# Thirty-two row-maximum sets moved from the front of an attention kernel into its first slots

**Profile.** How to read it: one execution, slowest core, us unless ns; L and a number is a source line. 1 busy time by engine, 2 the same in 40 slices (tenths; PEclk the granted TensorE clock), 3 DMA queues, 4 the chain that set the end, 5 groups by cost and what they waited for, 6 DMA issues and landing times.

```text
span 1646.3 us, 67790 instructions
## 1 busy us (share of the span) xinstructions
PE 1522.9 (93%) x28642; PEld 1186.6 (72%) x28642; DVE 1226.3 (74%) x3510; ACT 1111.0 (67%) x2053; POOL 483.3 (29%) x678
## 2 busy tenths in 40 slices
PE   5889999999999999999999999999999999889982
PEld 2347777777777777777777877787778676559982
DVE  7996667787878887888787878877885354636885
ACT  4437767777777777768776878687866774328771
POOL 4532030313131313140404040404010112562556
PEclk9899999999999999999999999999999999989996
DMA  3467657765455445445545554545324734225541
GB/s 84 142 195 212 151 140 176 187 166 152 103 139 115 133 111 133 112 128 127 143 88 147 113 146 79 153 110 153 56 72 109 219 91 112 79 98 139 165 142 36
DMA packets 489135, 212.10 MB, mean 129 GB/s; under 512 B 330663, under 2 KB 462436, under 8 KB 488832
## 3 DMA queue, kind: packets, MB, share of 16 engines
q1 hardware_dynamic: 474112, 165.75, 41.1%
q0 software_dynamic: 14720, 42.03, 7.5%
HBM read 105.73 MB, written 102.85 MB: 127 GB/s over the span
## 4 chain that ended last, share of the span: by engine, by line
PE 65%; DVE 18%; issue 5%; SPq 4%; DMA 3%; ACT 2%; POOL 2%; another core or an unknown queue 1%; POOLq 0%; ACTq 0%; DVEq 0%
PE pv L891 12%; DVE mx L1405 10%; PE mix L846 10%; PE sc L869 7%; PE rel L898 7%; PE sc L871 6%; PE mix L848 5%; PE sc L863 4%; PE sc L1054 3%; PE pv L1061 1%; PE rel L1000 1%; PE rel L1054 1%; DMA qm_d<-ks 1%; ACT w L1146 1%
## 5 line engine op out<-in xcount | busy, mean ns | idle before, releaser
L1146 ACT ACTIVATE w<-sc,escale 128x512 f32<-128x512 f32 x1024 | 683.5, 688 | 313.7 <-PE sc L871 181.1
L1405 DVE TENSOR_REDUCE mx<-mix 128x1 f32<-128x512 f32 x960 | 643.5, 684 | 195.4 <-PE mix L848 185.1
L846 PE MATMUL mix<-WE 128*32 128x512 f16 (+1 forms) x1968 | 390.2, 394 | 26.4 <-DVE mx L1405 13.1
L891 PE MATMUL pv<-w,shared_part 128*9 128x128 f32 x8192 | 372.1, 273 | 3.8 <-issue 3.6
L869 PEld LDWEIGHTS sc<-shared_part,Wt 96*128 96x128 f16 x5120 | 220.6, 97 | 86.1 <-issue 35.1
L848 PE MATMUL mix<-Wn,WE 128*32 128x350 f16 (+41 forms) x1968 | 277.8, 281 | 1.7 <-issue 1.7
L869 PE MATMUL sc<-shared_part,Wt 96*128 96x64 f16 x5120 | 259.4, 192 | 8.3 <-issue 4.0
L898 PE MATMUL rel<-w,shared_part 128*32 128x128 f32 x5120 | 258.4, 273 | 1.8 <-issue 1.8
L891 PEld LDWEIGHTS pv<-w,shared_part 128*9 128x9 f32 x8192 | 203.5, 90 | 73.9 <-issue 48.3
L871 PE MATMUL sc<-shared_part 104*128 104x128 f16 x2560 | 247.9, 218 | 0.6 <-issue 0.4
L1131 ACT ACTIVATE WE<-qp,hmask 128x256 f16<-128x256 f16 x500 | 215.6, 499 | 20.0 <-PE sc L848 20.0
(11 more groups left out here) (266 smaller groups left out, 1968.1 us busy)
## 6 DMA issues: line engine op xcount, KB each, us to landing
qm_d<-ks POOLq DMA_DIRECT2D x48, 512.0 KB, 4.6
shared_part<-qm_d SPq DMA_DIRECT2D x32, 768.0 KB
kt_d<-ks SPq DMA_DIRECT2D x48, 256.0 KB
shared_part<-kt_d SPq DMA_DIRECT2D x128, 96.0 KB
xs_d<-zrow SPq DMA_DIRECT2D x5, 2056.0 KB, 11.2
vs_d<-vst SPq DMA_DIRECT2D x16, 576.0 KB
shared_part<-vs_d SPq DMA_DIRECT2D x32, 288.0 KB
orl_d<-rel_s SPq DMA_DIRECT2D x512, 8.0 KB
```

Source lines behind the costliest of these rows:

```text
L846: nc.tensor.matmul(nat[rows, :], lq[:, rows], kn[b2][:, at:at + S], start=True, stop=False, skip_group_check=True)
L891: mm = nc.tensor.matmul(pv[b2][32 * g:32 * g + 9, P * hh:P * hh + P], VC[j][:, b2, 0 if near else 1, h, :], wt[:, :, b2, h, :], start=(j = ...
L1146: nc.scalar.activation(weights, products, ACT.Exp, scale=escale[:, 0:1]).then_inc(s["exp_done"], 1)
L1405: nc.vector.tensor_reduce(mx[:, k:k + 1], nat[:], AX.X, ALU.max).then_inc(s["mx_done"], 1)
```

**Starting point.**

| what | value |
|---|---|
| time, median of 3 runs | 1649.18 us (1648.82 to 1650.87) |
| the profiled execution | 1648.37 us, span 1646.3 us |
| TensorE matmuls busy | 1522.9 us (93%) |
| VectorE busy | 1226.3 us (74%) |
| ScalarE busy | 1111.0 us (67%) |
| GpSimd busy | 483.3 us (29%) |
| row-maximum reductions on shared banks (L1405) | 960, 684 ns each |
| mean granted TensorE clock | 0.976 |

**Task.**

```python
content = jnp.einsum('bhqd,bhkd->bhqk', q, k)
relative = jnp.einsum('bhqd,qkd->bhqk', q, rpk)      # rpk = rel_k[clip(key - query, -128, 128) + 128]
scores = (content + relative) / jnp.sqrt(jnp.float32(hd))
w = jax.nn.softmax(scores, axis=-1)
out = jnp.einsum('bhqk,bhkd->bhqd', w, v) + jnp.einsum('bhqk,qkd->bhqd', w, rpv)
...
x = x + _layernorm(_L0_attn_ref(_layernorm(x, axis=-1), ...), axis=-1)
x = x + _layernorm(_L0_ffn_ref(_layernorm(x, axis=-1), ...), axis=-1)
```

**Modification.** The first pair keeps 96 sets (of 128) in front of the first turn. Its last 32 are made in slots 0 to 15 of the first turn, two a slot. Slots 16 to 31 make two sets a slot as well, for the next pair, so that from slot 32 on the sets stand where they stood before. The masked copies for the next pair's first half move from the front into slots 0 to 7, two heads a slot, and those for its second half from slots 1 to 16 into slots 16 to 23. Two stores of maxima move to slots 9 and 17, and one load of queries from slot 3 to slot 17. The order of the shared banks is now worked out for each turn.

```diff
+    def sets_in(i, slot):
+
+        if i == 0 and slot < LATE_SETS:
+            return 2 * slot - LATE_SETS, 2 * slot + 1 - LATE_SETS
+        return (slot,)
...
@@ SyncE, in a turn
+                if i == 0 and slot in (9, 17):
+                    store_max(0, 1, 2 + slot // 16)
...
-                    if slot == 3:
+                    if slot == (17 if i == 0 else 3):
                         load_qn(i + 1, 0, 1)
...
-                    if slot % 16 == 1 and slot > 1:
+                    if slot == 25 if i == 0 and slot < 32 else slot % 16 == 1 and slot > 1:
                         store_max(i + 1, (slot // 16 - 1) // NT, (slot // 16 - 1) % NT)
@@ SyncE, in front of the turns
         store_q(1, 0)
-        store_max(0, 1, 2)
         store_kv(1, 0)
-        store_max(0, 1, 3)
         turns(sp, turn)
@@ TensorE
                 if nxt:
-                    wait_for_bank(pe, ("row max", slot), i, prev, nxt, nxt2)
-                    natural(i + 1, slot // 64, slot % 64, bank("row max", slot), abs(slot // 32 - slot // 8 % 4) > 1)
+                    for m in sets_in(i, slot):
+                        wait_for_bank(pe, ("row max", m), i, prev, nxt, nxt2)
+                        natural(i + 1 + m // 128, m // 64 % 2, m % 64, bank(i, "row max", m), abs(slot // 32 - slot // 8 % 4) > 1)
...
-        for k in range(128):
+        for k in range(128 - LATE_SETS):
...
-        pe.wait_ge(s["mx_done"], 128)
+        pe.wait_ge(s["mx_done"], 128 - LATE_SETS)
@@ ScalarE
                 for earlier in due:
+                    if i == 0 and earlier < 32:
+                        pair = earlier % LATE_HALF
+                        if pair < H // 2:
+                            by_head(1, 0, earlier // LATE_HALF, (2 * pair, 2 * pair + 1))
+                        continue
...
-        by_head(1, 0, 0, range(H))
@@ VectorE
                 if nxt:
-                    row_max(i + 1, slot // 64, slot % 64, bank("row max", slot))
+                    for m in sets_in(i, slot):
+                        row_max(i + 1 + m // 128, m // 64 % 2, m % 64, bank(i, "row max", m))
...
-        for k in range(128):
+        for k in range(128 - LATE_SETS):
...
+LATE_SETS = 32
+LATE_HALF = LATE_SETS // 2
```

More of the change, by code:

```diff
@@ L345, in slots_together, with jobs_of, bank @@
         return 4 if nxt and abs(slot // 32 - slot // 8 % 4) <= 1 else 2
[L347 to L360, removed]
+    def sets_in(i, slot):
+        if i == 0 and slot < LATE_SETS:
+            return 2 * slot - LATE_SETS, 2 * slot + 1 - LATE_SETS
+        return (slot,)
+    def jobs_of(i):
+        jobs = []
+        for slot in range(SLOTS):
+            jobs += [("row max", m) for m in sets_in(i, slot)]
+            for half in range(2):
+                if slot - 64 * half in PREPARE_PE:
+                    jobs.append(("prepare", half, PREPARE_PE[slot - 64 * half]))
+            for half in range(2):
+                if slot - FINISH[half] in FINISH_PE[half]:
+                    jobs.append(("finish", half, FINISH_PE[half][slot - FINISH[half]]))
+        assert len(jobs) % 2 == 0
+        return jobs
+    shared = [jobs_of(i) for i in range(NP)]
+    place = [{job: n for n, job in enumerate(jobs)} for jobs in shared]
+    def bank(i, *job):
+        return mix[place[i][job] % 2]
     def finishing(slot, i, prev):
@@ L369, in wait_for_bank @@
     def wait_for_bank(pe, job, i, prev, nxt, nxt2):
-        n, turns_back = place[job] - 2, 0
+        n, turns_back = place[i][job] - 2, 0
         while True:
             if n < 0:
-                if isinstance(i, int) and i == 0:
+                if i == 0:
                     return
-                n, turns_back = n + len(shared), 1
+                n, turns_back = n + len(shared[i - 1]), 1
                 nxt, nxt2 = True, nxt
-                prev = not isinstance(i, int) or i > 1
-            what, turn = shared[n], i - turns_back
+                prev = i > 1
+            what, turn = shared[i - turns_back][n], i - turns_back
             if what[0] == "row max" and nxt:
@@ L935, in turn @@
                         wait_for_bank(pe, job, i, prev, nxt, nxt2)
-                        prep(i + 1 + half, 1 - half, job[2], bank(*job))
+                        prep(i + 1 + half, 1 - half, job[2], bank(i, *job))
                 together = slots_together(slot, nxt)
@@ L948, in turn @@
                         wait_for_bank(pe, job, i, prev, nxt, nxt2)
-                        finish(i - half, half, job[2], bank(*job))
+                        finish(i - half, half, job[2], bank(i, *job))
         def prologue(n, b2, step, mix):
@@ L1178, in turn @@
                         step = prep_at[slot - 64 * half]
-                        prep(i + 1 + half, 1 - half, step, bank("prepare", half, min(step, 2)))
+                        prep(i + 1 + half, 1 - half, step, bank(i, "prepare", half, min(step, 2)))
                 due = (slot,)
@@ L1193, in turn @@
                     if (prev or half == 0) and slot - FINISH[half] in finish_at[half]:
-                        finish(i - half, half, finish_at[half][slot - FINISH[half]], bank("finish", half, 1))
+                        finish(i - half, half, finish_at[half][slot - FINISH[half]], bank(i, "finish", half, 1))
         prep(0, 0, 1, mix[0])
@@ L1610, in turn @@
                 if nxt:
-                    row_max(i + 1, slot // 64, slot % 64, bank("row max", slot))
+                    for m in sets_in(i, slot):
+                        row_max(i + 1 + m // 128, m // 64 % 2, m % 64, bank(i, "row max", m))
                 for half in range(2):
                     if (nxt2 if half else nxt) and slot - 64 * half in prep_at[half]:
-                        prep(i + 1 + half, 1 - half, prep_at[half][slot - 64 * half], bank("prepare", half, 3))
+                        prep(i + 1 + half, 1 - half, prep_at[half][slot - 64 * half], bank(i, "prepare", half, 3))
                 for n, half, since in finishing(slot, i, prev):
@@ L1620, in turn @@
                         step = steps[since]
-                        finish(n, half, step, bank("finish", half, 0 if step == 6 else 2))
+                        finish(n, half, step, bank(i, "finish", half, 0 if step == 6 else 2))
                     for at, part in place_at[half]:
                         if since == at:
-                            place_tokens(n, half, part, bank("finish", half, 3))
-        for k in range(128):
+                            place_tokens(n, half, part, bank(i, "finish", half, 3))
+        for k in range(128 - LATE_SETS):
             row_max(0, k // 64, k % 64, (*mix, *sc)[k % 4])
@@ L1647, in _ @@
             if since >= SLOTS - FINISH[0]:
-                place_tokens(last, 0, part, bank("finish", 0, 3))
+                place_tokens(last, 0, part, bank(last, "finish", 0, 3))
                 if part in hidden_at:
```

**Effect.** Run time stayed within half a per cent, up by 0.4%.

The changed kernel takes 1656.95 us in the median of 26 runs, the kernel before 1650.21 us in 26 runs beside them. The ratio is 1.004, with a 95% interval of 1.0024 to 1.0056: slower by 0.4%, about 6.7 us. The profiled execution has a span of 1653.6 us (1646.3 before).

What follows compares the result with a forecast made beforehand. VectorE was taken to bound the front, and three nearly full engines with two shared banks slots 0 to 31; 15 us gained less 10 given back saves 5, so 1644 us, range 1637.5 to 1650.5.

Steps and rivals of the forecast that it cites:

- The start, 15 us earlier: Front: leaving 32 sets out removes at most 19.6 us; with transfers landing near 102.5 us, the first turn starts about 15 earlier.
- The new wait in front: Ahead of the first turn: a wait for the first tile's keys and values, expected to land near 102.5 us.
- The sums of VectorE and ScalarE: Slots 0 to 31: 32 sets add 22 us to VectorE, about 46 in all; 16 mask copies add 8 to ScalarE's 30.77.
- The sum of TensorE: Slots 0 to 31: 32 sets at 0.31 us add 10 us to 37.14, about 47 us.
- The slots, 50 us: First turn, slots 0 to 31: imperfectly fed engines and two shared banks make them take 50 us, 10 more than before.
- ScalarE's copies: Slots 0 to 7 and 16 to 23 pay for two mask copies a slot; 16 copies of 0.5 us add 8 us.
- The other side: Slots 0 to 31: engines take turns instead of overlapping; slots take 59 us, kernel ends at 1653 us; slower given 0.07.
- The banks' half: Slots 0 to 31: the claim that engines take turns through the two shared banks, part of the 59 us case.
- the ScalarE half: Slots 0 to 31: the claim that engines take turns through ScalarE's queue order, part of the 59 us case.
- Behind slot 32: From slot 32 to the end of the kernel: nothing changes.

**Why the prediction was wrong.**

The prediction was 1644 us, 5 us faster, with a range up to 1650.5 us. The changed kernel is 6.7 us slower than the kernel before and lies outside the range.

**Main cause.** The first 32 slots of the first turn take 60.2 us instead of 40.6. They give back 19.6 us for a start that is 13.35 us earlier, and 19.6 - 13.35 gives the 6.2 us by which slot 32 is late. The cause is the doubled sets. With the 32 moved sets left out altogether, and the mask copies where they stood before, the start was as early and the slots took 42.4 us; with the doubled sets kept and the copies spread out they took 60.1 us. More than half of what the doubled sets cost, 10.5 of 17.8 us (60.2 - 42.4), is in the two halves of a set (its matmuls and its reduction): with the reductions over 128 of 512 columns the slots took 54.0 us, with matmuls of 64 columns as well 49.6 us. The other 7.2 us are not divided. That the halves cost so much because they alternate through two banks is read from the waits and not shown by an experiment: VectorE waited 18.2 us for TensorE (7.1 us of it before the first set), TensorE's weight loads waited 14.2 us for VectorE, and a round of two slots (a reduction of 0.70 us, the refilling of two banks, values, scores, and the next reduction) took 2.97 us; no run gave the slots more banks.

**The start, 15 us earlier: right but for 1.65 us.** It was 13.35 us. VectorE ended the front at 98.66 us, and the last transfer of the first tile landed at 103.72 us where 102.5 us was estimated. The new wait in front was forecast and is there, 8.82 us of idle TensorE.

**The sums of VectorE and ScalarE: right.** VectorE was forecast at about 46 us and was busy for 45.6 us; ScalarE at 39 us, and it was 37.7 us. The sum of TensorE was not right, and it belongs to the next point.

**The slots, 50 us: the step that failed.** The prediction took the fullest engine's sum, 47 us on TensorE (37 us before, and 32 sets of 0.31 us), added 3 us for imperfect feeding, and so sized the give-back at 10 us; it was 19.6 us. Both terms were too small. TensorE was busy for 55.2 us of 60.5 (by rows whose ends are modelled), 18.1 us more than before, or 0.56 us for each set added, and it stood still for the other 5.3 us. The 0.31 us was read from the start of a set to the start of what followed it, in an unbroken stream of matmuls. A set that stood between two waits for VectorE held TensorE for 0.55 us, as the timeline of the changed kernel has it (150.00 to 150.55, the next set at 150.60):

```profile
150.00 0.44 PE L856 MATMUL mix<-WE 128*32 128x512 f16 x4
...
150.27 0.28 PE L858 MATMUL mix<-Wn,WE 128*32 128x254 f16 x4
...
150.60 0.15 PEld L856 LDWEIGHTS mix<-WE 128*32 128x32 f16 x4 [0.38 <-DVE mx L1420]
```

How much of the 18.1 us is due to such waits, no run separates: with the reductions cut short the weight loads waited only 2.7 us for VectorE, and TensorE was still busy for 50.7 us of 55.

In the front the same sets came every 0.6 us on four banks, with TensorE doing little else, and VectorE was busy for 23.86 us of the 24 from 93 to 117 us in the kernel before. In the slots two banks hold only two sets, and TensorE does them in a fixed order with values and scores between. VectorE was nearly full from 109 to 124 us (4.5 to 4.9 of each 5 us), ran dry most in slots 8 to 23 (busy for 22.1 us of 31.5), and was busy for 10.32 us of the last 12.5; for those last 8 slots, which took 8.5 us before the change, two reductions a slot are by themselves more than the old time. The Trainium skill, page "Perfetto Trace Analysis", section "Optimization Strategy", reads a gap that repeats on the engine that should be saturated as a sign that there may not be enough room for the next tile; the repeated gaps in front of the reductions (1.87 and 2.65 us where the values of four slots stand between, 0.32 us where those of two do) fit that, but no run here gave the sets more room.

**ScalarE's copies: no gain from spreading them.** The prediction let slots 0 to 7 and 16 to 23 pay for the bunched copies. With 16 of them back in the front and the others one a slot over slots 16 to 31, the 32 slots took 60.1 us, unchanged: what slots 0 to 7 gained, slots 8 to 15 lost, and slots 16 to 23 took 16.17 us where they had taken 16.16. ScalarE was full from 139 to 149 us of the changed kernel all the same, so it stands close behind: with both halves of the sets cut short those 8 slots still took 14.93 us (10.61 before the change), with ScalarE busy for 5.50 us of 5.50 in a stretch of them.

**The pieces of values: a small part.** Summing the values after each slot instead of after four or two brought 2.1 us of the 60.2.

**The other side, named and undervalued.** The prediction's rival was that the engines take turns through the two banks and ScalarE's order, with 59 us for the slots and 1653 us in all. The slots took 60.2 us. The banks' half of that sentence is what the waits show, the ScalarE half fell, and 0.07 was too small a chance for it. The 59 us came without a working, so that it is off by only 1.2 us is partly luck.

**Behind slot 32: as forecast.** The two profiles agree there within 1.0 us. How far a gain in front would carry through is less sure: with the sets left out, slot 32 came 11.7 us earlier, and the median fell by 4.8 us only (ratio 0.9958, 0.9928 to 0.9988, or 2 to 12 us). That profile is 7.6 us longer behind slot 32 than the kernel before; why stays open.

**What to carry to other kernels.**

Work that one engine does without a gap in a stretch of its own is not cheap to hide in a stretch where that engine has idle time, if the two-engine hand-over has few buffers there. Its price there is not the time that a unit takes in an unbroken stream (0.31 us a set on TensorE here, 0.56 us measured), and the waits of both engines for each other come on top. Moving 32 sets that came every 0.6 us saved 13.35 us in front and cost 19.6 us behind. An experiment that takes work from TensorE should be read with the granted clock beside it: with the matmuls of the sets cut to 64 columns it was 0.73 over the slots where it had been 0.96, which hid a part of the saving.

**What the runs showed of the hardware.**

- A small store stood on the chain to the start of the turn. Some transfers of the first tile wait for two stores of maxima (4 KB each), and in the chain of waits the landing took 2.07 us in the changed kernel and 7.08 us with the copies put back, where SyncE's code and data were the same; the first scores came at 103.86 us and at 107.37 us. The store is not alone in it: with the values summed after each slot the landing took 4.12 us, and the scores came at 103.52 us. The Trainium skill, page "DMA: Bandwidth & Descriptors", section "Latency and other measured facts", gives 2 us for the access latency of the memory at high load; 7.08 us is far more than that accounts for. Before the change the first scores waited for VectorE's last reduction instead (2.20 us by the weight load's row), so a late store had slack there.

In the chain of the changed kernel, and in that with the copies put back:

```profile
88.69 2.07 DMA qt_d<-ms
...
98.08 5.64 DMA shared_part<-vs_d
```

```profile
88.15 7.08 DMA qt_d<-ms
...
102.11 5.12 DMA shared_part<-vs_d
107.23 0.14 issue
```

- The granted clock fell to half in the idle wait before the first scores (0.50 from 101 to 104 us), and how long it stayed there differed with TensorE's work. The changed kernel was busy for 5.00 us of 5 from 104 to 109 us, and had 1.00 from 109 to 114 us; with 64-column matmuls TensorE was busy for 9.03 us of 11 from 101 to 112 us and for 5.45 us of 7 from 112 to 119 us, and the clock was 0.50 in both.
- The same code from slot 32 to the end took between 1486.1 and 1495.5 us in eight profiles. A change of 5 us in 1650 is seen in the stage where it acts before it is seen in one run's total.
